# Weight slabs fetched a phase early, and transposes deferred by a tile, in a transformer layer on 8 cores

### What is the reference?

```python
x = x + attn(layernorm(x), wq, wk, wv, wo)      # x: 2 x 4096 x 2048, 16 heads of 128, rotary
x = x + ffn(layernorm(x), w_gate, w_up, w_down) # inner width 8192

# attn: q, k, v projections, rotary on q and k,
#       softmax(q k^T / sqrt(128)) v, then @ wo.T
# ffn:  h = silu(x @ w_gate) * (x @ w_up)
#       of every 4 neighbours of h the 2 with the largest magnitude are kept
#       h_sparse @ w_down
```

### What was edited?

The four rotary tables and the first slabs of wk, wv and wq are asked for before phase 1, on GpSimd's queue (the tables stood on SyncE's). The first gate slab is asked for behind the first 16 matmuls of phase 4, and has a buffer that lives from phase 3 on; the first up slab is still asked for after phase 4's barrier. Attention has two buffers for the exponentials in place of four. In phase 4 a tile's transposes are emitted behind the next tile's matmuls and normalisation, the normalised tile has two buffers, the squares are written over the x tile, and the store of the transposed tile goes from SyncE's queue to ScalarE's.

```diff
+        tbl_toks = [
+            p.op("gpsimd", lambda e: e.dma_start(
+                out=cosF[:, :].rearrange("p (t z) -> p t z", z=64),
+                in_=cos_d.rearrange("(t p) z -> p t z", p=128)), sem="gwD"),
...
+        ]
+        t_wk0 = p.op("gpsimd", lambda e: e.dma_start(
+            out=wsbv(wk0_sb), in_=wk_view[:, :, 0:512]), waits=[], sem="gwA")
+        t_wv0 = p.op("gpsimd", lambda e: e.dma_start(
+            out=wsbv(wv0_sb), in_=wv_view[:, :, 0:512]), waits=[], sem="gwB")
+        t_wq0 = p.op("gpsimd", lambda e: e.dma_start(
+            out=wsbv(wq0_sb), in_=wq_view[:, :, 0:512]), waits=[], sem="gwC")
         with contextlib.ExitStack() as sc:
             NP1 = 6
...
-            t_wk_next = p.op("gpsimd", lambda e: e.dma_start(
-                out=wsbv(wk_sb[0]), in_=wk_view[:, :, 0:512]), waits=[], sem="gwA")
...
+            t_wk_next = t_wk0
+            t_wv_next = t_wv0
+            t_wq_next = t_wq0
...
-            expT = [T(sc, f"expT{i}", [128, 1024], BF16) for i in range(4)]
+            expT = [T(sc, f"expT{i}", [128, 1024], BF16) for i in range(2)]
...
-                            es = kp % 4
+                            es = kp % 2
...
+                    if qt == 0 and oc == 0:
+                        twg0_holder[0] = p.op("gpsimd", lambda e: e.dma_start(
+                            out=wgs0[:, :].rearrange("p (hc c) -> p hc c", c=1024),
+                            in_=wg_view[:, :, 0:1024]), waits=[tw], sem="gwB")
...
-                xt_free[sl] = ev_toks[-1]
+
                 tst = p.op("sync", lambda e, qt=qt, sl=sl: e.dma_start(
                     out=s_x2[qt * 128:(qt + 1) * 128, :], in_=x2_sb[sl][:, :]), waits=ev_toks,
                     sem=("ldC", "ldD")[sl])
-                ta = ln_tile(x2_sb[sl], sq2[sl], ln2_sb, ev_toks + [ln2_war[sl], ln2war2],
+                ta = ln_tile(x2_sb[sl], x_t[sl], ln2_sb[sl], ev_toks + [ln2_war[sl], ln2war2],
                              so=8 * sl)
                 ln2_war[sl] = ta
+                xt_free[sl] = ta
                 x2_free[sl] = [tst, ta]
...
+                if pend4[0] is not None:
+                    pend4[0]()
+                    pend4[0] = None
+
+                def post4(qt=qt, sl=sl, ta=ta):
+                    nonlocal ln2war2, psT2_free, ln2T_free
+                    ev2 = []
+                    last_tt = None
+                    for g in range(2):
+                        tts = None
+                        for k in range(8):
+                            hc = g * 8 + k
+                            tts = p.op("tensor", lambda e, hc=hc, k=k, sl=sl: e.transpose(
+                                psT2[:, k * 128:(k + 1) * 128],
+                                ln2_sb[sl][:, hc * 128:(hc + 1) * 128], ident[:, :]),
+                                waits=([ta, psT2_free] if k == 0 else []), inc=(k == 7))
+                        last_tt = tts
+                        tev = p.op("vector", lambda e, g=g: e.tensor_copy(
+                            ln2T_sb[:, g * 1024:(g + 1) * 1024], psT2[:, :]),
+                            waits=[tts, ln2T_free])
+                        psT2_free = tev
+                        ev2.append(tev)
+                    ln2war2 = last_tt
+                    tl2 = p.op("scalar", lambda e, qt=qt: e.dma_start(
+                        out=s_ln2T[qt, :, :], in_=ln2T_sb[:, :]), waits=ev2, sem="ldG")
+                    ln2T_free = tl2
+
+                pend4[0] = post4
...
+            twg0_holder[1] = p.op("gpsimd", lambda e: e.dma_start(
+                out=wus[0][:, :].rearrange("p (hc c) -> p hc c", c=1024),
+                in_=wu_view[:, :, 0:1024]), waits=[], sem="gwC")
...
+                if ig == 0:
+                    twg, twu = twg0_holder
+                else:
```

More of the change, by code:

```diff
@@ L171, in ln_tile, with wsbv @@
             return ta
+        p12_scope = contextlib.ExitStack()
+        cosF = p12_scope.enter_context(nc.sbuf_tensor("cosF", [128, NT * 64], F32))
+        sinF = p12_scope.enter_context(nc.sbuf_tensor("sinF", [128, NT * 64], F32))
+        cosqF = p12_scope.enter_context(nc.sbuf_tensor("cosqF", [128, NQT * 64], F32))
+        sinqF = p12_scope.enter_context(nc.sbuf_tensor("sinqF", [128, NQT * 64], F32))
+        wk0_sb = p12_scope.enter_context(nc.sbuf_tensor("wk0_sb", [128, NHC * 512], BF16))
+        wv0_sb = p12_scope.enter_context(nc.sbuf_tensor("wv0_sb", [128, NHC * 512], BF16))
+        wq0_sb = p12_scope.enter_context(nc.sbuf_tensor("wq0_sb", [128, NHC * 512], BF16))
+        wq_view = wqT_d.rearrange("(hc p) d -> p hc d", p=128)
+        wk_view = wkT_d.rearrange("(hc p) d -> p hc d", p=128)
+        wv_view = wvT_d.rearrange("(hc p) d -> p hc d", p=128)
+        def wsbv(t):
+            return t[:, :].rearrange("p (hc c) -> p hc c", c=512)
+        tbl_toks = [
+            p.op("gpsimd", lambda e: e.dma_start(
+                out=cosF[:, :].rearrange("p (t z) -> p t z", z=64),
+                in_=cos_d.rearrange("(t p) z -> p t z", p=128)), sem="gwD"),
+            p.op("gpsimd", lambda e: e.dma_start(
+                out=sinF[:, :].rearrange("p (t z) -> p t z", z=64),
+                in_=sin_d.rearrange("(t p) z -> p t z", p=128)), sem="gwD"),
+            p.op("gpsimd", lambda e: e.dma_start(
+                out=cosqF[:, :].rearrange("p (t z) -> p t z", z=64),
+                in_=cosq_d.rearrange("(t p) z -> p t z", p=128)), sem="gwD"),
+            p.op("gpsimd", lambda e: e.dma_start(
+                out=sinqF[:, :].rearrange("p (t z) -> p t z", z=64),
+                in_=sinq_d.rearrange("(t p) z -> p t z", p=128)), sem="gwD"),
+        ]
+        t_tbl = tbl_toks[-1]
+        t_wk0 = p.op("gpsimd", lambda e: e.dma_start(
[4 more added lines that the diff above has]
+            out=wsbv(wq0_sb), in_=wq_view[:, :, 0:512]), waits=[], sem="gwC")
         with contextlib.ExitStack() as sc:
@@ L276, in build_nc @@
             lnP2 = [T(sc, f"p2lnT{i}", [128, D], BF16) for i in range(2)]
[L277 to L283, removed]
+            wk_sb = [wk0_sb, T(sc, "wk_sb1", [128, NHC * 512], BF16)]
+            wv_sb = [wv0_sb, T(sc, "wv_sb1", [128, NHC * 512], BF16)]
+            wq_sb = [wq0_sb, T(sc, "wq_sb1", [128, NHC * 512], BF16)]
             rA = T(sc, "rA", [128, 256], F32)
@@ L294, in build_nc @@
             psTk = T(sc, "psTk", [128, 512], BF16, psum=True)
[L296 to L317, removed]
             lnP2_free = [None, None]
@@ L489, in build_nc @@
                 wq_free[wksl] = last_mm
+        p12_scope.close()
         p.barrier()
+        p45_scope = contextlib.ExitStack()
+        wgs0 = p45_scope.enter_context(nc.sbuf_tensor("wgs0", [128, NHC * 1024], BF16))
+        wg_view = wg_d.rearrange("(hc p) i -> p hc i", p=128)
+        wu_view = wu_d.rearrange("(hc p) i -> p hc i", p=128)
+        twg0_holder = [None, None]
         o_scope = contextlib.ExitStack()
@@ L512, in build_nc @@
             psS_free = [None, None]
-            expT_free = [None] * 4
+            expT_free = [None] * 2
             psSum_free = [None, None]
@@ L599, in build_nc @@
             x2_sb = [T(sc, f"x2sb{i}", [128, D], F32) for i in range(2)]
-            sq2 = [T(sc, f"sq2_{i}", [128, D], F32) for i in range(2)]
-            ln2_sb = T(sc, "ln2_sb", [128, D], BF16)
+            ln2_sb = [T(sc, f"ln2sb{i}", [128, D], BF16) for i in range(2)]
             ln2T_sb = T(sc, "ln2T_sb", [128, D], BF16)
@@ L612, in build_nc @@
             ln2war2 = None
+            pend4 = [None]
             for qt in range(NQT):
@@ L669, in build_nc @@
         with contextlib.ExitStack() as sc:
-            wgs = [T(sc, f"wgs{i}", [128, NHC * 1024], BF16) for i in range(2)]
-            wus = [T(sc, f"wus{i}", [128, NHC * 1024], BF16) for i in range(2)]
+            wgs = [wgs0, T(sc, "wgs1", [128, NHC * 1024], BF16)]
+            wus = [T(sc, "wus0", [128, NHC * 1024], BF16),
+                   T(sc, "wus1", [128, NHC * 1024], BF16)]
+            twg0_holder[1] = p.op("gpsimd", lambda e: e.dma_start(
+                out=wus[0][:, :].rearrange("p (hc c) -> p hc c", c=1024),
+                in_=wu_view[:, :, 0:1024]), waits=[], sem="gwC")
             l2t = [T(sc, f"l2t{i}", [128, D], BF16) for i in range(2)]
@@ L682, in build_nc @@
             psT5 = T(sc, "psT5", [128, 1024], BF16, psum=True)
-            wg_view = wg_d.rearrange("(hc p) i -> p hc i", p=128)
-            wu_view = wu_d.rearrange("(hc p) i -> p hc i", p=128)
             wg_free = [None, None]
@@ L702, in build_nc @@
                 isl = slice(ig * 1024, (ig + 1) * 1024)
[L703 to L708, removed]
+                if ig == 0:
+                    twg, twu = twg0_holder
+                else:
+                    twg = p.op("gpsimd", lambda e, s=isl, wsl=wsl: e.dma_start(
+                        out=wgs[wsl][:, :].rearrange("p (hc c) -> p hc c", c=1024),
+                        in_=wg_view[:, :, s]), waits=[wg_free[wsl]], sem=("gwB", "gwA")[wsl])
```

(4 more changed lines are left out.)

### What did one profiled run look like?

One profiled execution on the slowest core, in us unless ns is written; L12 is line 12 of the kernel. 1 busy time (PEld: TensorE's weight loads), 2 busy tenths in 40 slices (PEclk: granted clock), 3 DMA queues, 4 the chain that ended last, 5 costly groups with the idle time before them and its releaser, 6 DMA issues.

```text
span 4029.9 us, 44340 instructions; the slowest of 8 cores (3968.7 to 4029.9 us)
## 1 busy us (share of the span) xinstructions
PE 3352.3 (83%) x16256; PEld 1512.3 (38%) x16256; DVE 1401.3 (35%) x3075; ACT 930.9 (23%) x900; POOL 44.5 (1%) x37
## 2 busy tenths in 40 slices
PE   2327989989989959999999652999999999198979
PEld 1213444444444423333333321444444444043434
DVE  6642444444444411111111220555555555100000
ACT  6640000000000026777776110122222222000000
POOL 0000000000000000000000000000000000000000
PEclk9999999999999979999999776999999999598989
DMA  8768356356453481111110228577755551799983
GB/s 255 240 172 166 111 132 147 113 141 140 116 130 108 122 195 56 47 48 48 47 48 1 89 98 137 115 139 139 137 113 118 117 122 51 142 213 223 250 205 144
DMA packets 233140, 517.25 MB, mean 128 GB/s; under 512 B 17888, under 2 KB 130528, under 8 KB 218592
## 3 DMA queue, kind: packets, MB, share of 16 engines
q1 hardware_dynamic: 60752, 296.28, 23.3%
q0 software_dynamic: 92688, 134.22, 22.9%
q10 hardware_dynamic: 79488, 83.92, 6.0%
HBM read 552.11 MB, written 96.47 MB: 161 GB/s over the span
## 4 chain that ended last, share of the span: by engine, by line
PE 73%; DVE 8%; DMA 6%; ACT 4%; another core or an unknown queue 4%; issue 3%; SPq 1%; DVEq 0%; ACTq 0%; POOLq 0%
PE psK L363 13%; PE psY L865 11%; PE psV L372 10%; PE psU L729 9%; PE psG L720 9%; PE psSum L565 6%; PE psS L546 5%; PE psO L573 5%; PE psW L624 2%; DVE stat L200 2%; DMA p2lnT<-s_ln1T 2%; ACT expT L560 2%; DMA p2lnT<-s_qln 1%; PE psTl L241 1%
## 5 line engine op out<-in xcount | busy, mean ns | idle before, releaser
L560 ACT ACTIVATE expT<-psS 128x1024 bf16<-128x1024 f32 x512 | 520.8, 1024 | 221.0 <-PE psS L546 221.0
L865 PE MATMUL psY<-wds,hts 128*128 128x512 bf16 x2048 | 447.8, 382 | 123.9 <-DMA wds<-wd 123.9
L363 PE MATMUL psK<-wk_sb,p2lnT 128*128 128x512 bf16 x2048 | 466.1, 381 | 65.0 <-DMA p2lnT<-s_ln1T 65.0
L720 PE MATMUL psG<-wgs,l2t 128*128 128x512 bf16 x2048 | 454.7, 380 | 40.0 <-DMA wgs<-wg 40.0
L729 PE MATMUL psU<-wus,l2t 128*128 128x512 bf16 x2048 | 455.1, 381 | 20.5 <-DMA wus<-wu 20.5
L372 PE MATMUL psV<-wv_sb,p2lnT 128*128 128x512 bf16 x2048 | 462.9, 379 | 0.0
L865 PEld LDWEIGHTS psY<-wds,hts 128*128 128x128 bf16 x2048 | 201.5, 98 | 370.0 <-issue 132.1
L565 PE MATMUL psSum<-expT,ones 128*128 128x512 bf16 x1024 | 304.2, 378 | 39.5 <-ACT expT L560 39.5
L584 DVE RECIPROCAL rs<-psSum 128x512 f32<-128x512 f32 x32 | 107.5, 3358 | 653.1 <-PE psSum L565 633.7
L546 PE MATMUL psS<-Qp,Kp 128*128 128x512 bf16 x1024 | 301.1, 381 | 37.3 <-DMA Qp<-s_qT 37.3
L573 PE MATMUL psO<-expT,Vp 128*128 128x512 bf16 x1024 | 304.7, 379 | 0.0
(11 more groups left out here) (85 smaller groups left out, 2387.2 us busy)
## 6 DMA issues: line engine op xcount, KB each, us to landing
p2lnT<-s_ln1T SPq DMA_DIRECT2D x128, 512.0 KB, 3.8
hts<-s_hT SPq DMA_DIRECT2D x32, 2048.0 KB, 13.3
xin<-x SPq DMA_DIRECT2D x32, 1024.0 KB, 8.3
l2t<-s_ln2T SPq DMA_DIRECT2D x64, 512.0 KB, 4.9
wgs<-wg POOLq DMA_DIRECT2D x8, 4096.0 KB, 39.2
wus<-wu POOLq DMA_DIRECT2D x8, 4096.0 KB, 67.3
wds<-wd POOLq DMA_DIRECT2D x4, 8192.0 KB, 121.8
s_ln1T<-lnT ACTq DMA_DIRECT2D x32, 512.0 KB, 8.1
```

What stands on the lines that cost most here:

```text
L363: tk = p.op("tensor", lambda e, hc=hc, sl=sl, w_sb=w_sb: e.matmul(psK[sl][:, :], lnP2[sl][:, hc * 128:(hc + 1) * 128], w_sb[:, hc * 512:(h ...
L560: texp = p.op("scalar", lambda e, ss_=ss_, es=es: e.activation(out=expT[es][:, :], in_=psS[ss_][:, :], func=AF.Exp, scale=float(ESC)), wai ...
L720: tg = p.op("tensor", lambda e, hc=hc, half=half, wsl=wsl, lsl=lsl, gsl=gsl: e.matmul(psG[gsl][:, half * 512:(half + 1) * 512], l2t[lsl][: ...
L865: ty = p.op("tensor", lambda e, ic=ic, wsl=wsl, hsl=hsl, psl=psl: e.matmul(psY[psl][:, :], hts[hsl][:, ic * 128:(ic + 1) * 128], wds[wsl][ ...
```

### How fast was the old version?

| what | value |
|---|---|
| time, median of 2 (lowest to highest) | 4032.37 us (4030.05 to 4034.7) |
| the profiled execution, its own time | 4031.51 us |
| its span, slowest core (all cores) | 4029.9 us (3968.7 to 4029.9) |
| TensorE matmuls busy | 83% of the span |
| VectorE, ScalarE busy | 35%, 23% |
| chain that ended last | PE 73%, DVE 8%, DMA 6%, ACT 4% |
| phase 1 | 0 to 279 us |
| phase 4 | 2217 to about 2445 us |
| a key/value tile of phase 2 in its steady stretch | about 7.13 us |

### Faster or slower?

Change in run time: -1.9%.

| what | before | after |
|---|---|---|
| time, median | 4031.1 us | 3963.6 us |
| ratio after to before (95% interval) | | 0.9806 (0.9787 to 0.9825) |
| profiled execution, its own time | 4031.51 us | 3946.51 us |
| its span, slowest core (all cores) | 4029.9 us (3968.7 to 4029.9) | 3945.0 us (3895.3 to 3945.0) |

The ratio compares executions in which no die ran at a lowered clock, and is the number to go by; the medians hold others too. It makes the kernel 78 us faster ((1 - 0.9806) x 4031.1).

The account below looks back on a forecast made before the run. Phase 1's pace was taken as set by a chain through VectorE, not by transfers. Savings of 28 + 30 + 24 = 82 us off 4032 gave 3950 us, range 3905 to 3992.

Parts of the forecast that it names:

- The start of gate and up: Start of phase 5: only the up slab is waited for, so up matmuls start at 2482 instead of 2511.9 us, 30 us saved.
- The output projection: Phase 4: 4.2 us for six gaps and 9 us for the first, less 10 us for slowed x loads, gives 24 us.
- The rival: Phase 4, from a follow-up: earlier x tiles do the work, so moving the store alone saves 23 us or more; no chance given.
- Entry of phase 2: From phase 1's barrier into the key tiles: 98.9 us becomes 47, saving 52; less 24 lost in phase 1, net 28.
- the term for phase 1: Phase 1: its loads share the DMA engines, which have little idle time, with the moved bytes; an estimated 24 us lost.
- Attention: Attention does not change: halving the exponential buffers adds no wait that TensorE's order did not already impose.
- The strongest case against the forecast: Moved transfers starve phase 1, losing 90 us against 52 saved, projection and late slab gaining nothing: 4070 us; slower 0.04.

### Why was the prediction right, and where its terms were off?

The forecast was 3950 us, 82 us faster, with about even odds of passing 2%. The ratio was 0.9806, or 78 us, with 2% inside its interval. The main cause is that three waits in which TensorE stood idle were shortened, each by itself: with the early tables and slabs alone the kernel took 0.9924 of its time, with the gate slab alone 0.9929, with the deferred transposes alone 0.9923. Their product is 0.978, which the intervals of these three (each about 0.003 to either side) do not tell from the whole. One overlap shows in the stages: the deferral shortened phase 4 by 32 us alone and by 27 us when the gate slab's transfer ran beside it (229.1 to 202.0).

**The start of gate and up, forecast 30 us: right.** The argument was that the up slab, asked for alone, takes as long as the gate slab had. It took 38.75 us where the gate slab had taken 35.27, and the stretch from phase 4's last transposes to the first up matmul fell from 68.8 to 41.1 us, with the gate slab alone to 39.0.

**The output projection, forecast 24 us: 23, right with its mechanism.** Phase 4 went from 225.3 to 202.0 us. The forecast said that VectorE would run the next normalisation before it copied the first half of the transposes, so that TensorE still waits, and that only the time from VectorE's last statistic to the next matmuls shrinks, from 5.2 to about 2 us. The trace shows that wait, 7.42 us in the tile shown, and 2.24 us in place of 5.32. With the copies put ahead of the normalisation a tile took 17.4 us in place of 23.9, and the kernel 0.9708 of the time before. The forecast took off 10 us because the gate slab slows two x tiles; it was 9 (202.0 against 193.0 with the deferral alone), nearly all in one x tile. In the kernel before, without the deferral, the gate slab cost phase 4 only 4 us. The rival was that the x tiles asked for earlier did the work: moving the store to another queue alone gave 0.9989 (0.9959 to 1.0018). The Trainium skill, DMA: Bandwidth & Descriptors, section Issuing engines are not separate DMA queues, says that starting transfers from several engines saves only the time it takes to initiate them. Here the moved store saved more on its queue, since it no longer held SyncE until VectorE's copies were done: the next x tile was asked for 1.15 us after the start of the last residual sum in place of 13.51. Yet phase 4 gained only 3 us from it (225.3 to 222.1).

**Entry of phase 2, forecast 28 us net: 33, by errors that partly cancel.** The forecast was 52 us saved at the entry less 24 lost in phase 1. Measured were 45 saved and 7 lost, and 5 more lost in the rest of phase 2, where no cause was found (with the tables and slabs early alone it lost 1). That the net came out near is luck. The first error is one of reading: the forecast took the key matmuls at 377.8 us for the fourth tile, and so 98.9 us for three tiles. The chain of waits lists only the tiles that lie on it. TensorE's own timeline before has every tile:

```profile
326.30 5.15 PE L363 MATMUL psK<-wk_sb,p2lnT 128*128 128x512 bf16 x16 [52.36 <-DMA p2lnT<-s_ln1T]
...
334.73 3.62 PE L363 MATMUL psK<-wk_sb,p2lnT 128*128 128x512 bf16 x16
...
341.86 3.62 PE L363 MATMUL psK<-wk_sb,p2lnT 128*128 128x512 bf16 x16
...
352.68 5.30 PE L363 MATMUL psK<-wk_sb,p2lnT 128*128 128x512 bf16 x16 [3.52 <-DMA p2lnT<-s_ln1T]
...
361.50 3.62 PE L363 MATMUL psK<-wk_sb,p2lnT 128*128 128x512 bf16 x16
...
370.55 3.61 PE L363 MATMUL psK<-wk_sb,p2lnT 128*128 128x512 bf16 x16 [1.76 <-DMA p2lnT<-s_ln1T]
...
377.67 3.62 PE L363 MATMUL psK<-wk_sb,p2lnT 128*128 128x512 bf16 x16
```

It was the seventh. The wait was nearly all ahead of the first tile, 52.36 us, and the later ones are 3.52 and 1.76 us, not the 9 to 10 us of the loads, which mostly run under matmuls. With the forecast's own 6 us left for the first load, the entry could give some 46 us, not 52; it gave 45.2.

The second error is the term for phase 1: it was charged 24 us because its DMA engines had little idle time, and it lost 7. The transfers do fill the engines (share 1.04 from 40 to 180 us, 0.79 before), yet VectorE starts a tile every 6.5 us as before, and waits for x in the first three tiles only. The 7 us are a late start: with the slabs alone early phase 1 took 274.1 us against 273.6 before, with the tables alone 280.4. The first x tile landed as before, 7.6 us after its issue; the third took 23.6 us in place of 14.0, with the tables alone 21.3, with the slabs alone 15.0 (slowest cores). Asked for behind the second x tile, tables and slabs together cost phase 1 nothing (273.0 us). The Trainium skill, DMA: Bandwidth & Descriptors, section Queues, rings and completion order, says that each DMA engine takes turns between the queues. That x tiles kept coming beside 6 MB of slabs fits this; how a turn is sized here, and why 2.5 MB in rows of 256 bytes held the third x tile more than the slabs did, no run shows.

The forecast also did not see what made up that entry. In the kernel before, SyncE spent 24.2 us issuing the four tables ahead of the first activation load, and the load itself then took 23.61 us while the second and third slab were still in transfer. The first slab had landed some 16 us before the load did. So the slabs cost time there not by being late themselves: with them early and the tables left in place, the issue took 12.7 us and the load 5.65. With the tables early and the slabs left in place, it was the first slab that TensorE waited for, 23.9 us. Tables early alone left 24.8 of the 53.3 us, slabs early alone 22.3, both early 8.4; with phase 1 and phase 2 counted in, the slabs alone brought 27 of the 36 us and the tables alone 8.

**Attention: right.** With half of the exponential buffers it and the waits around it took 790.1 us, before 787.9; with the gate slab alone, which has the two buffers too, 787.4.

**What was not forecast:** phase 6, which the change does not touch, took 481.9 us in place of 474.8. In the other kernels it lay between 472.3 and 488.3 without order, so it is not explained here.

The strongest case against the forecast, a starved phase 1 that loses 90 us, did not come: phase 1 lost 7 us, all in its first x tiles, and kept its pace afterwards beside the extra transfers.

### What carries over to other kernels?

In this kernel a fetch behind a barrier was worth about what TensorE idled there, and it cost the phase it was moved into only where that phase waited for its own data: look for its waits, not for the DMA's busy share, and let its first loads land first. When two things are asked for behind one barrier, test each alone, for they may hide or slow each other. When work is deferred past the next tile, check the order on every engine it passes through; here the copy behind the normalisation kept 40 us back that moving three lines gave.

### What did the runs show of the hardware that was not expected?

The 16 DMA engines at a share of 1.04 moved 283 GB/s from 40 to 180 us of phase 1, and 243 GB/s at 0.79 before; the median x tile took 11.5 us to land against 8.3, and VectorE waited for none after its first three (18.5 us in all, 8.8 before).

Issuing a table of 256-byte rows on SyncE's queue took up to 12.65 us while slabs were in transfer, and 5.73 us at most when they were not; both are for a table of 256 KB. The load of 512 KB behind the four tables took 23.61 and 5.65 us.

In phase 4 of core 0 the mean granted clock was 0.80 before, 0.83 after and 0.91 with the copies ahead; the same 640 matmuls kept TensorE busy for 138.5, 135.3 and 127.7 us. So in these three kernels shorter gaps between tiles went with a higher clock and with less time in the matmuls themselves.
